# Moving planned issue times in a software-pipelined Mamba layer, with two queues reordered

## The edit

It alters planned times and nothing else: no instruction, tile, semaphore or wait is added or removed. Sorted modulo the 17.5 us of a chunk, TensorE's steady order stays as it was (in0, in1, bc, gate0, out, gate1, dt0, bg, bs, dt1). ScalarE's order was first silu, silu(gate0), second silu, copy bt, silu(gate1); it becomes first silu, silu(gate0), copy bt, second silu, silu(gate1). VectorE's order was conv block 0, conv block 1, scaling of the norm (L433), final add x of chunk i-2 (L1931), then L1911; it becomes conv block 0, final add x of chunk i-2, conv block 1, scaling, L1911. The second moe1 is planned 0.7 us earlier, as are most of the last steps of a chunk.

```diff
--- before.py
+++ after.py
@@ -1755,9 +1755,9 @@
 
 
     MA_USES = (("in0", 2, 0.0, "dve", "conv0"), ("in1", 3, 1.0, "dve", "conv1"), ("gate0", 4, 4.0, "act", "sz0"),
-               ("gate1", 5, 12.3, "act", "sz1"), ("dt0", 4, 13.5, "act", "m0"), ("dt1", 5, 17.3, "act", "m1"),
-               ("bc", 6, 19.4, "dve", "ct"), ("bg", 6, 33.0, "act", "g"), ("bs", 7, 34.1, "dve", "gm"),
-               ("out", 5, 41.3, "dve", "x"))
+               ("gate1", 5, 9.0, "act", "sz1"), ("dt0", 4, 13.5, "act", "m0"), ("dt1", 5, 17.1, "act", "m1"),
+               ("bc", 6, 19.4, "dve", "ct"), ("bg", 6, 32.4, "act", "g"), ("bs", 7, 33.5, "dve", "gm"),
+               ("out", 5, 40.7, "dve", "x"))
     MA_AT = {name: after for name, _, after, _, _ in MA_USES}
 
     def ma_bank_of(i, name):
@@ -1805,7 +1805,7 @@
                 yield ma_at[i] + 10.8 + 0.8 * blk
                 eng.wait_ge(*ma_dve(i, f"conv{blk}"))
                 eng.activation(t, t, ACT.Silu, bias=col("m1cb", blk)).then_inc(ma_act(i, f"silu{blk}")[0])
-                yield ma_at[i] + 10.9 + 2.9 * blk
+                yield ma_at[i] + 10.9 + 0.8 * blk
                 eng.wait_ge(*ma_pe(i, f"gate{blk}"))
                 if i >= MA_LANES:
                     eng.wait_ge(*ma_dve(i - MA_LANES, "x"))
@@ -1817,7 +1817,7 @@
             c = ACROSS[i]
             for blk in range(2):
                 t, v = ma_tile(i, f"xc{blk}"), psum[:, 2 + blk, :]
-                yield ma_at[i] + 5.0 + 3.0 * blk
+                yield ma_at[i] + 5.0 + 3.2 * blk
                 eng.wait_ge(*ma_act(i, f"cv{blk}"))
                 if c % 2 and blk == 0:
                     eng.wait_ge(*ma_act(ACROSS.index(c - 1), "tail1"))
@@ -1893,11 +1893,11 @@
                 yield ma_at[i] + 25.4 + 0.7 * o
                 eng.wait_ge(*ma_act(i, f"exp{o}"))
                 eng.activation(a, a, ACT.Ln, bias=1.0).then_inc(ma_act(i, f"ln{o}")[0])
-            yield ma_at[i] + 30.2
+            yield ma_at[i] + 28.9
             eng.wait_ge(*ma_pe(i, "bc"))
             eng.wait_ge(*ma_dve(i, "m0a"))
             eng.activation(a0[0:16, :], psum[0:16, 6, :], ACT.Copy).then_inc(ma_act(i, "bt")[0])
-            yield ma_at[i] + 35.1
+            yield ma_at[i] + 34.5
             eng.wait_ge(*ma_pe(i, "bg"))
             eng.activation(a0, psum[:, 6, :], ACT.Copy).then_inc(ma_act(i, "g")[0])
 
@@ -1906,39 +1906,39 @@
             a, m = (ma_tile(i, "a0"), ma_tile(i, "a1")), (ma_tile(i, "m0"), ma_tile(i, "m1"))
             xc = ma_tile(i, "xc0"), ma_tile(i, "xc1")
             for o in range(2):
-                yield ma_at[i] + 28.6 + 1.4 * o
+                yield ma_at[i] + 28.0 + 1.4 * o
                 eng.wait_ge(*ma_act(i, f"ln{o}"))
                 eng.tensor_tensor(m[o], a[o], m[o], ALU.add).then_inc(ma_dve(i, f"m{o}a")[0])
-                yield ma_at[i] + 29.3 + 1.4 * o
+                yield ma_at[i] + 28.7 + 1.4 * o
                 eng.wait_ge(*ma_dve(i, f"m{o}a"))
                 eng.tensor_tensor(m[o], m[o], xc[o], ALU.mult).then_inc(ma_dve(i, f"dt{o}")[0])
-            yield ma_at[i] + 31.6
+            yield ma_at[i] + 31.0
             eng.wait_ge(*ma_act(i, "bt"))
             eng.tensor_tensor(a[1][0:16, :], psum[32:48, 6, :], a[0][0:16, :], ALU.mult).then_inc(ma_dve(i, "ct")[0])
             g = a[0]
-            yield ma_at[i] + 36.1
+            yield ma_at[i] + 35.5
             eng.wait_ge(*ma_act(i, "g"))
             eng.wait_ge(*ma_pe(i, "bs"))
             eng.tensor_tensor(g, psum[:, ma_bank_of(i, "bs"), :], g, ALU.mult).then_inc(ma_dve(i, "gm")[0])
             for k in range(2):
-                yield ma_at[i] + 36.8 + 0.7 * k
+                yield ma_at[i] + 36.2 + 0.7 * k
                 eng.wait_ge(*ma_dve(i, "gm"))
                 eng.scalar_tensor_tensor(out=xc[k], in0=xc[k], scalar=col("m1D", k), in1=g, op0=ALU.mult,
                                          op1=ALU.add).then_inc(ma_dve(i, f"y{k}a")[0])
-            yield ma_at[i] + 45.9
+            yield ma_at[i] + 43.0
             xs = chunk(ACROSS[i])
             eng.wait_ge(*ma_pe(i, "out"))
             eng.tensor_tensor(xs, psum[:, 5, :], xs, ALU.add).then_inc(ma_dve(i, "x")[0])
 
     def pool_ma(eng, chunks):
         for i in chunks:
-            yield ma_at[i] + 31.5
+            yield ma_at[i] + 30.9
             m0, m1 = ma_tile(i, "m0"), ma_tile(i, "m1")
             eng.wait_ge(*ma_dve(i, "dt1"))
             eng.tensor_tensor(m0, m0, m1, ALU.add).then_inc(s.ma_sum)
             for k in range(2):
                 xc, sz = ma_tile(i, f"xc{k}"), ma_tile(i, f"sz{k}")
-                yield ma_at[i] + 38.3 + 1.5 * k
+                yield ma_at[i] + 37.7 + 1.5 * k
                 eng.wait_ge(*ma_dve(i, f"y{k}a"))
                 eng.tensor_tensor(xc, xc, sz, ALU.mult).then_inc(s.ma_y)
 
@@ -1951,7 +1951,7 @@
     on_dve += lanes(dve_ma_conv, MA_LANES) + lanes(dve_ma_back, MA_LANES)
     on_pool += lanes(pool_ma, MA_LANES)
 
-    plan_moe1(ma_at[-1] + 40.8)
+    plan_moe1(ma_at[-1] + 40.1)
 
 
 
```

## What the kernel has to compute

```python
x = x + 0.5 * L1_ffn(layernorm(x))      # 8 experts, top 2 (moe1, first time)
x = x + L1_attn(layernorm(x))           # Mamba block: the change is here
x = x + 0.5 * L1_ffn(layernorm(x))      # moe1, second time

# L1_attn: d_inner 256, causal depthwise convolution of 4 taps
xz = x @ in_proj_w.T
x_p, z = split(xz, 2)                                # in0 in1, gate0 gate1
xc = silu(causal_conv4(x_p, conv_w) + conv_b)        # cv, conv, silu
dt = softplus(xc @ dt_proj_w.T + dt_proj_b)          # dt0 dt1, abs, m, exp, ln
B_ssm, C_ssm = split(xc @ x_proj_w.T, 2)             # bc
s  = sum(xc * dt, axis=-1, keepdims=True)            # m0a .. bs
y  = sum(s * B_ssm * C_ssm, axis=-1, keepdims=True) + xc * D_param   # bt ct bg g gm y
y  = y * silu(z)                                     # sz
return y @ out_proj_w.T                              # out, then the final add x
```

## The kernel as it stood

| | |
|---|---|
| median of 3 runs | 3347.11 us (3346.75 to 3349.37) |
| the profiled execution, its own time | 3346.75 us |
| span of the profile | 3345.0 us |
| PE (TensorE) busy | 2973.2 us, 89% |
| DVE (VectorE) busy | 2390.9 us, 71% |
| ACT (ScalarE) busy | 2002.1 us, 60% |
| POOL (GpSimd) busy | 882.7 us, 26% |

### Profiler output for the unedited kernel

The page is one execution under the profiler, slowest core; times in us unless marked ns, Lnnn a source line. Parts: engine busy times, 40 slices in busy tenths (PEclk is TensorE's granted clock), DMA queues, the critical chain, the costliest instruction groups (busy, mean ns, idle before and its releaser), DMA issues. The chain is left out here.

```text
span 3345.0 us, 43971 instructions
## 1 busy us (share of the span) xinstructions
PE 2973.2 (89%) x14254; PEld 1851.0 (55%) x14254; DVE 2390.9 (71%) x5307; ACT 2002.1 (60%) x3426; POOL 882.7 (26%) x971
## 2 busy tenths in 40 slices
PE   7998899898999998899887777888999998899998
PEld 5776333233777663356553333355677766677776
DVE  5666788785554776777766878867777777577776
ACT  4443667677444446744346766544577775377786
POOL 1020433422000001210003776710133332033332
PEclk9999999999999999999998888899999999799999
DMA  2000122210100330023333222224311010001111
GB/s 89 1 15 25 57 62 66 77 62 33 36 1 0 116 100 13 1 87 99 102 114 106 89 76 89 80 80 139 99 36 48 29 51 4 22 27 51 45 32 54
DMA packets 117868, 193.37 MB, mean 58 GB/s; under 512 B 18396, under 2 KB 31132, under 8 KB 117512
## 3 DMA queue, kind: packets, MB, share of 16 engines
q1 hardware_dynamic: 116056, 187.68, 17.6%
q10 hardware_dynamic: 1584, 2.88, 0.2%
HBM read 172.23 MB, written 18.25 MB: 57 GB/s over the span
## 5 line engine op out<-in xcount | busy, mean ns | idle before, releaser
L420 POOL TENSOR_TENSOR norm_rstd<-norm_rstd,minus_half 128x4 f32<-128x4 f32 (+1 forms) x136 | 176.6, 1299 | 1187.4 <-DVE norm_rstd L407 1176.9
L2532 ACT ACTIVATE main_tiles_r<-banks,feature_cols 128x512 fp32r<-128x512 f32 x512 | 353.1, 690 | 187.5 <-PE banks L262 165.9
L2540 DVE TENSOR_TENSOR main_tiles_r<-main_tiles,main_tiles_r 128x512 fp32r<-128x512 f32 x512 | 383.5, 765 | 68.0 <-ACT main_tiles L2533 66.2
L986 DVE TENSOR_REDUCE gate_scratch<-banks 128x2 f32<-128x1024 f32 (+2 forms) x320 | 345.0, 1114 | 90.1 <-PE banks L251 60.6
L1146 ACT ACTIVATE main_tiles<-banks 128x512 f32<-128x512 f32 (+1 forms) x608 | 314.5, 581 | 127.1 <-PE banks L1127 85.6
L260 PE MATMUL banks<-normed_pairs,moe_weights 128*128 128x512 f32 x740 | 368.2, 498 | 13.3 <-ACT main_tiles L2533 6.4
L2577 POOL TENSOR_TENSOR normed<-normed,main_tiles 128x512 f32<-128x512 f32 x128 | 217.9, 1702 | 532.8 <-DVE main_tiles L2566 532.8
L2533 ACT ACTIVATE main_tiles<-banks,feature_cols 128x512 f32<-128x512 f32 x512 | 349.9, 683 | 0.0
L260 PE MATMUL banks<-main_tiles_r,moe_weights 128*128 128x512 f32 x700 | 308.9, 441 | 31.9 <-DVE main_tiles_r L2540 26.9
L262 PE MATMUL banks<-normed_pairs,moe_weights 128*128 128x512 f32 x740 | 292.0, 395 | 0.0
L261 PE MATMUL banks<-normed_pairs,moe_weights 128*128 128x512 f32 x740 | 291.7, 394 | 0.0
(11 more groups left out here) (374 smaller groups left out, 6672.2 us busy)
## 6 DMA issues: line engine op xcount, KB each, us to landing
main_tiles<-gates_d SPq DMA_DIRECT2D x400, 256.0 KB, 3.2
mamba_tiles<-c_rows_d SPq DMA_DIRECT2D x92, 256.0 KB, 3.3
spare_nat<-c_rows_d SPq DMA_DIRECT2D x36, 256.0 KB, 3.4
found_d<-main_tiles SPq DMA_DIRECT2D x32, 256.0 KB, 2.0
parts_d<-bf_parts SPq DMA_DIRECT2D x48, 128.0 KB, 1.8
q_stacks<-parts_d SPq DMA_DIRECT2D x192, 32.0 KB
k_stacks<-parts_d SPq DMA_DIRECT2D x192, 32.0 KB
weight_staging<-in_w SPq DMA_DIRECT2D x22, 256.0 KB, 3.8
```

What stands on the lines that cost most here:

```text
L420: eng.tensor_tensor(rstd[:, k, 1, 0:w], rstd[:, k, 0, 0:w], minus_half[:, 0:w], ALU.pow).then_inc(s.norm_pow)
L986: eng.tensor_reduce(o.rearrange("p (n s) -> p s n", s=2)[:, :, j0:j0 + per], psum[:, b0:b0 + 2, 0:per * (k1 - k0)].rearrange("p s (n c) -> ...
L2532: eng.activation(pair_3(j)[0], psum[:, 2 + j % 2, :], ACT.Relu, bias=bias)
L2540: eng.tensor_tensor(lo, h3_of(j), hi.bitcast(F32), ALU.subtract).then_inc(s.m3_lo)
```

## On the chip

Change in run time: +0.55%.

The changed kernel takes 3366.28 us (median of 5 runs, 3363.28 to 3376.97) against 3347.11 us in the same comparison: a ratio of 1.0055, 95% interval 1.0043 to 1.0067, so 14 to 22 us more.

A forecast was written before the change was run, and what follows sets the result against it. It took the loop of ScalarE's table loads, SiLU, dt0 and TensorE's in-order work as the bound; delays of 2 x 1.4 + 4 x 1.75 = 9.8 us gave 3357.0 us, between 3350.0 and 3367.0.

The forecast's parts named there:

- That gate1's wait for the add didn't set the period: First Mamba layer, TensorE: the 17.6 us in six waits don't set the period, as dt0 still waits 0.79 us afterwards.
- the strongest way to the other side: Mamba layer: if the final-add wait set the period, gate1 regains most of 17.6 us, about 3333 us; faster given 0.08.
- The delay of one chunk at full clock: Mamba loop: dt0 starts later by 1.4 us in an even chunk, about 1.8 us in an odd one.
- a part that the forecast took as neutral: After the Mamba loop: the shift of the next stage's plan was taken as neutral.
- the delay that comes again in each chunk: Mamba loop, chunks 2 to 7: the dt0 delay closes a loop and recurs, 2 x 1.4 + 4 x 1.75 = 9.8 us.

## Afterwards

### Why the prediction was right in its direction and short in its size

The prediction was 3357.0 us with a range of 3350 to 3367; 3366.28 lies at its upper edge, and the increase was 19 us where 9.8 was summed. Later comparisons put the kernel before at 3350 to 3351 us (52 runs) and 28 more runs of the changed kernel left its median at 3366.28, so over all runs on record the increase is nearer 16 to 17 us; that too is well over 9.8.

**What cost the time.** VectorE was made to wait, with work in hand, for the out projection. With the final add moved ahead of the second convolution block, VectorE stood idle for 1.66 us in an even chunk and 1.27 in an odd one, and that block, the scaling and everything behind came late. The copy, moved ahead of the second SiLU on ScalarE, puts that SiLU off by 0.5 us in any case; it also needs one of those late results, and so passed the delay straight on to dt0 and to the next out projection. That closes a loop, so it is paid in every chunk. Shown by taking it apart: with only the copy moved the kernel was 0.20% slower, with only the add moved 0.29%, with both 0.55%. So each move costs by itself, and 0.20 and 0.29 are too near to say which costs more. With the add behind the second block, where its input is ready, and the copy not moved, it was 0.04% slower, which can't be told from nothing: it is the wait that costs, not the add's place ahead of the scaling. The Trainium skill, "TensorE: Matmul & The Clock Gate", the part on engine queue depths, calls ScalarE and VectorE strict FIFO; by that rule an instruction that isn't ready holds all behind it, and the trace agrees: nothing passed the add in its 1.66 us.

**That gate1's wait for the add didn't set the period: right.** TensorE's wait for it fell from 17.6 to 4.3 us and no chunk got shorter. It only changed into waits for the scaling (8.3 us before, 21.3 after) and for the second SiLU (3.1 before, 13.5 after), both ahead of the same dt0. With the add right behind the second convolution block gate1 started 1.3 us earlier and nothing came late, and even so the full-clock period stayed at 17.4 us. So the strongest way to the other side, that gate1 would give back most of those 17.6 us (3333 us), had no ground.

**The delay of one chunk at full clock: right to the tenth.** 1.4 us for an even and 1.75 for an odd chunk, 9.8 in all, were forecast; dt0 was to start 6.27 us after the out projection ends, and did. With TensorE's idle time filled in both kernels, by matmuls on constant data whose result nobody reads, the clock stayed at 2.4 GHz from the third chunk on; the chunks took 18.8 and 19.2 us against 17.4 and 17.5, and the whole loop 9.2 us longer.

**What was left out: TensorE's clock, and the way out of the layer.** The forecast took its durations from periods at or near full clock, 17.4 us. The kernel before has such periods beside others of 19 to 20 us, in which the granted clock falls to 1.2 GHz for a while (a mean of 0.84 over the one of 20.0 us). In the changed kernel TensorE stood idle three times ahead of dt0 (0.78, 2.38 and 1.32 us in an even chunk), and in its profile the clock fell in every chunk, mostly just at dt0, which then took 3.65 instead of 1.95 us: periods of 20.5 to 20.9 us. From first to last dt0 the profiles lie 16.0 us apart, against 9.2 with the idle time filled, so in this one pair of profiles 6.8 are the clock's. Another 2 to 3 us lie behind the last dt0, a part that the forecast took as neutral. The term of the sum that was mis-sized is the delay that comes again in each chunk, put at 1.4 to 1.8 us in six chunks, or 1.4 over each of the seven periods from first to last dt0 (9.8 / 7): in the profiles it measured 2.3 us a period as the kernels ran (16.0 / 7), and 1.3 with the idle time filled (9.2 / 7). That idle time brings the spells is shown by the filled kernels: in the profile of each the spells are gone from the third chunk on, and by the ratios they are 11 us (changed kernel; nearer 9 over all its runs) and 9 us (kernel before) faster than the unfilled ones. Filling most of the longest stretch alone didn't do it. The Trainium skill, same page, "A second HAM failure mode: psum-queue depth-cycling", tells of another kernel that frequent short idle times between groups of matmuls let the clock oscillate between its two levels; the trace agrees, with a spell in each period and no single idle stretch of TensorE in a steady chunk over 2.8 us.

**What stays open.** The clock's 6.8 us are known from one profile of each kernel, and the medians don't bear them out. Filled, so nearly without spells, the two kernels still lie 16 us apart (give or take 4.5), which is as much as the 16 to 17 us that all unfilled runs give: the spells cost the kernel before about as much, 9 us, as the changed one, and their share in the difference may be near nothing. Nor do the profiles hold all of the 16 us: the filled pair's layers differ by 12.0 us, 9.2 in the loop, 0.2 ahead of it and 2.6 behind the last dt0. Of the 2.6, 1.3 are the last out projection, which took 3.66 us against 2.35 because more of it ran at the low clock; the rest wasn't taken apart, and there the add of chunk 6 also changes places with small VectorE instructions of the router. The other 4 us or so may be chance, as the interval reaches down to 12. So the loop's 9.2 us are shown, and what makes up the remainder isn't.

### What to carry to other kernels

Before an instruction is moved forward in an in-order queue, read when its input is done: placed too early, it stops work that was ready, and if that work feeds a loop over the chunks, the stop is paid once a chunk. A wait that looks large (here 17.6 us of TensorE for the add) is worth nothing while another wait for the same next step ends later. And a sum made from periods at full clock can come out too low where the change adds idle time on TensorE ahead of work on the critical path: look at the granted clock of several periods, of the kernel before as well, and not of one.

### What the runs showed that was not expected

- Several short idle stretches ahead of dt0, none over 2.8 us, went with a low-clock spell in each steady chunk of the changed kernel; with the longest mostly filled a spell still came in all but one of them, and with all three mostly filled none came in five periods running. The length of the longest stretch alone doesn't tell where they come: TensorE of the kernel before stood idle for 3.30 us at a time in each of two periods whose mean clock was 1.00 and 0.99 (17.4 and 17.5 us).
- Filling idle time with matmuls whose result nobody reads made the kernel before 0.26% faster (0.16 to 0.36%, 3342.53 us), although it adds work to TensorE, the engine with the largest busy share.
- The unchanged code ahead of the layer took between 1273.6 and 1285.7 us in the eight profiles: a single profile's span can't settle a difference of 10 us, the stretch that the change touches can.
